# Three attention layers in one kernel: the layer norm's row arithmetic moved from VectorE to GpSimd

## The chip, the cores and the metric

The kernel runs on one core of a Trainium2 chip. The metric is the device time of one execution in microseconds (us); the figure for a kernel is the median of its runs. The engines are TensorE (PE in the profile, PEld its weight loads), VectorE (DVE), ScalarE (ACT), GpSimd (POOL) and SyncE (SP), which issues the transfers. Each engine works through its own list of instructions in order and waits on semaphores.

## The reference

16 sequences of 256 rows by 256 features pass three attention layers with 16 heads of 16 features. Layers 0 and 1 belong to one block, layer 2 with its own projections to a second one. Cut to what matters:

```python
# block one: layers 0 and 1, then a feed-forward part
mask0 = 1.0 - jnp.all(x == 0, axis=2, keepdims=True)
z  = _mha(x, x, Wq1, Wk1, Wv1, mask0, causal=True)         # out * mask0
x1 = _layernorm(x + z, ln1_g, ln1_b)                       # (x-m)/sqrt(v+EPS)*g + b
mask1 = 1.0 - jnp.all(x1 == 0, axis=2, keepdims=True)
z  = _mha(x1, context, Wq2, Wk2, Wv2, mask1, causal=False) # out * mask1
x2 = _layernorm(x1 + z, ln2_g, ln2_b)
z  = jnp.maximum(x2 @ fc1_w.T + fc1_b, 0.0) * mask0
z  = (z @ fc2_w.T + fc2_b) * mask0
x3 = _layernorm(x2 + z, ln3_g, ln3_b)
# block two: layer 2, keys masked by key_value_mask
q, k, v = x3 @ Wq.T + bq, ctx @ Wk.T + bk, ctx @ Wv.T + bv
out = softmax(q k^T / 4, masked) v @ Wo.T + bo
y  = _layernorm(x3 + out, ln_gamma, ln_beta)
```

So there are four layer norms for each sequence: after layer 0, after layer 1, after the feed-forward part, and at the end.

## The kernel before

**Units and slots.** A unit is one layer of one sequence. Four sequences form a group; a group has 12 units: four of layer 0, four of layer 1, four of layer 2, and four groups follow one another (48 units). The work is a pipeline over slots: in slot s, unit s gets its queries and keys, unit s-1 its row maxima, units s-2 and s-3 their scores and values, unit s-3 its division, residual and norm, and unit s-4 (layer 1 only) its feed-forward part. Slot numbers are counted modulo 12 in what follows: slots 0 to 3 make queries and keys of layer 0, 4 to 7 of layer 1, 8 to 11 of layer 2. A norm of layer 0 falls in slots 3 to 6, one of layer 1 in slots 7 to 10, one of layer 2 in slots 11 to 14, a feed-forward norm in slots 8 to 11.

**Steps.** A slot has 16 steps, one for each head. In each step TensorE makes the scores of one head of unit s-1 for the row maxima (L682 to L688), VectorE reduces them (L1014, L1017), TensorE makes the scores of a head of the unit before (L714 to L720), and ScalarE takes their exponential (L871). Every other task stands at a step in the table TASKS (L74 to L94), a list written out in the source: (task, how many slots after the unit's own, layers). `slot_tasks` turns it into one order, and every engine runs the tasks that it has a part in, in that order. So the order in TASKS is the order of the waits on each engine.

**Queries and keys.** TensorE makes them in PSUM (q_a, q_b, k_a, k_b), ScalarE writes them to SBUF as f32 (`qk`) and rounded to f16 (`hl`, first part; L846 to L855), GpSimd subtracts the two to get the low f16 part (`low_part`, L466 to L471). SyncE then sends both parts through a scratch in DRAM into a stacked tile (`make_stack`, L356 to L382): keys and queries each go out when their low part is there, then all come back, then a row of biases follows: for layers 0 and 1 the length bias that VectorE counts in step 11 (`count`), for layer 2 a key bias from DRAM. The first maxima of the next slot wait for that stack (L676).

**Division, residual, norm.** VectorE divides the attention output (`divide`, step 6), adds the masked product to the rows (`plus_x`, L1042), takes mean and variance (`norm`, step 8, or 13 for layer 2), GpSimd takes the reciprocal root (`root`, L482), VectorE writes (y - mean) * rstd into `xn` (`scaled`, L1079, at a later step), and two things go on from there: TensorE transposes `xn` (`x_T`, `ffn_T`) and ScalarE applies gain and bias per feature while it copies the transpose (L878), and GpSimd applies gain and bias in the row layout for the next residual (`gained`, L490).

**Feed-forward part** of unit s-4: fc2 in steps 0 and 1, residual in 1, norm in 3, scaling in 4, transpose in 6; queries of layer 2 follow in step 7 of the same slot.

## Time and profile before

| | us |
|---|---|
| median of 3 runs | 1321.84 (1321.63 to 1328.21) |
| span of the profiled execution (first to last instruction) | 1339.7 |
| TensorE busy | 1138.4 (85%) |
| VectorE busy | 858.7 (64%) |
| ScalarE busy | 702.9 (52%) |
| GpSimd busy | 433.5 (32%) |

The profiled execution is another one than the timed runs; its span is the only time it has. Busy time is the union of an engine's instructions; waiting counts as idle. The largest groups are ScalarE's exponentials (420.8 us), VectorE's maxima (342.8 and 139.0 us), and TensorE's score and value products (L688, L736 and L720, some 210 to 218 us each). GpSimd's groups are the low parts (L470, 96 of 1.185 us), gain and bias (L500, L507), and the roots (L488, 64 of 0.702 us). TensorE's mean granted clock is 0.898, where 1 is 2.4 GHz and 0.5 is 1.2 GHz.

### The profile page before, as it was taken

What the parts mean: (1) busy time and instruction counts of PE and PEld (TensorE: products, weight loads), DVE (VectorE), ACT (ScalarE), POOL (GpSimd) and SP (SyncE); (2) the same over time, 40 slices, a digit from 0 to 9 for tenths busy, and PEclk for the clock granted to TensorE, in tenths of its full rate; (3) what the DMA queues carried; (4) which work ended last, traced back from release to release, by engine and by line L of the source; (5) the groups of instructions that cost most, each with busy time, mean ns of one, the idle gap of its engine ahead of it and who ended that gap; (6) DMA issues with size and microseconds to landing.
All of it is one profiled execution on the core that took longest, in us unless ns stands there. A gap on an engine that the chain in (4) does not pass through costs nothing.

```text
span 1339.7 us, 26407 instructions
## 1 busy us (share of the span) xinstructions
PE 1138.4 (85%) x10112; PEld 787.9 (59%) x10112; DVE 858.7 (64%) x1948; ACT 702.9 (52%) x1400; POOL 433.5 (32%) x377
## 2 busy tenths in 40 slices
PE   4789988888879979887997989988899888888885
PEld 2566656665557656555565765655566666555643
DVE  3656776765546766776554776766666657677652
ACT  2445555664445555655453555655465455566553
POOL 2223333432222333443222333443232233334311
PEclk8888889997889888999787988999899889899977
DMA  6542332234432332234333342243335324322310
GB/s 197 143 77 65 74 71 49 57 70 85 93 90 65 83 69 49 56 69 83 72 88 82 71 89 49 57 85 60 72 80 120 80 57 81 64 49 57 74 27 21
DMA packets 94671, 99.80 MB, mean 74 GB/s; under 512 B 11669, under 2 KB 82117, under 8 KB 94405
## 3 DMA queue, kind: packets, MB, share of 16 engines
q1 hardware_dynamic: 94536, 98.00, 34.3%
q8 instruction: 86, 1.41, 0.5%
q14 instruction: 49, 0.39, 0.1%
HBM read 67.87 MB, written 29.37 MB: 73 GB/s over the span
## 4 chain that ended last, share of the span: by engine, by line
PE 47%; DMA 19%; DVE 15%; issue 4%; DVEq 4%; SPq 3%; POOL 2%; ACT 2%; ACTq 2%; PEld 1%; POOLq 0%; PEldq 0%
PE pj L579 11%; DMA stack<-len_bias 9%; PE po L736 8%; DMA stack<-key_bias 6%; PE pj L587 5%; PE mb L688 5%; PE eb L720 4%; DVE rowmax L1017 4%; PE pj L746 4%; DMA qk_scratch<-hl 4%; DVEq L947 3%; SPq L374 2%; DVE xn L1083 2%; DVE keep L980 2%; ACTq L856 2%
## 5 line engine op out<-in xcount | busy, mean ns | idle before, releaser
L871 ACT ACTIVATE probs<-eb 128x512 f32<-128x512 f32 (+1 forms) x768 | 420.8, 563 | 476.0 <-PE eb L720 268.6
L1017 DVE TENSOR_REDUCE rowmax<-mb 128x2 f16<-128x512 f32 x512 | 342.8, 692 | 193.7 <-PE mb L688 184.9
L688 PE MATMUL mb<-stack 65*128 65x256 f16 x1024 | 214.2, 293 | 81.4 <-DMA stack<-key_bias 32.6
L1014 DVE TENSOR_REDUCE blockmax<-mb 128x3 f16<-128x384 f32 x256 | 139.0, 555 | 127.5 <-PE mb L685 124.3
L736 PE MATMUL po<-probs,vt 128*32 128x256 f32 x3072 | 217.6, 406 | 1.0 <-ACT probs L871 1.0
L470 POOL TENSOR_TENSOR hl<-qk,hl 128x512 f16<-128x512 f32 x96 | 113.7, 1185 | 320.5 <-ACTq L856 320.3
L720 PE MATMUL eb<-stack 66*128 66x256 f16 x1024 | 209.5, 288 | 2.7 <-ACT probs L871 1.9
L688 PEld LDWEIGHTS mb<-stack 65*128 65x128 f16 x1024 | 86.5, 102 | 169.8 <-DVE rowmax L1017 68.8
L488 POOL TENSOR_TENSOR rstd<-var_eps,minus_half 128x2 f32<-128x2 f32 x64 | 44.9, 702 | 325.4 <-DVE var_eps L1058 325.2
L736 PEld LDWEIGHTS po<-probs,vt 128*32 128x32 f32 x3072 | 86.2, 117 | 81.9 <-issue 46.9
L720 PEld LDWEIGHTS eb<-stack 66*128 66x128 f16 x1024 | 101.5, 104 | 28.1 <-ACT probs L871 10.1
L682 PE MATMUL mb<-stack 65*128 65x128 f16 x256 | 60.4, 236 | 57.9 <-DMA stack<-len_bias 35.8
L579 PE MATMUL pj<-xT,w_sb 128*128 128x256 f32 x384 | 105.6, 414 | 0.0
L579 PEld LDWEIGHTS pj<-xT,w_sb 128*128 128x128 f32 x384 | 75.2, 211 | 10.8
L682 PEld LDWEIGHTS mb<-stack 65*128 65x128 f16 x256 | 26.1, 102 | 89.6 <-DMA stack<-len_bias 39.6
L517 POOL TENSOR_TENSOR ctxm<-ctx_hl,mrow 128x1024 f16<-128x1024 f16 x16 | 34.2, 2136 | 136.7 <-ACTq L889 136.7
L500 POOL TENSOR_TENSOR x<-xn,rows_sb 128x512 f32<-128x512 f32 x48 | 61.0, 1271 | 53.1 <-DVEq L1087 53.1
L684 PE MATMUL mb<-stack 65*128 65x256 f16 x256 | 75.9, 296 | 0.0
L714 PE MATMUL eb<-stack 66*128 66x256 f16 x256 | 75.3, 294 | 0.3 <-ACT probs L871 0.3
L587 PE MATMUL pj<-x_hl,w_hl 128*128 128x256 f16 x384 | 68.3, 330 | 8.4 <-DVE w_hl L1110 8.4
L876 ACT COPY oT<-po 128x512 f32<-128x512 f32 x96 | 56.4, 588 | 23.0 <-PE po L736 22.8
L507 POOL TENSOR_TENSOR x<-x,rows_sb 128x512 f32<-128x512 f32 x48 | 61.5, 1282 | 6.9
(105 smaller groups left out, 1937.2 us busy)
## 6 DMA issues: line engine op xcount, KB each, us to landing
qk_scratch<-hl SPq DMA_DIRECT2D x96, 256.0 KB, 2.5
stack<-qk_scratch SPq DMA_DIRECT2D x192, 128.0 KB, 4.4
stack<-qk_scratch SPq DMA_DIRECT2D x96, 256.0 KB, 5.3
stage<-in_xT SPq DMA_DIRECT2D x16, 256.0 KB, 5.0
x<-in_x SPq DMA_DIRECT2D x16, 256.0 KB, 2.7
stage<-in_ctxT SPq DMA_DIRECT2D x16, 256.0 KB, 3.0
out_y<-xn SPq DMA_DIRECT2D x16, 256.0 KB, 2.3
rows_sb<-in_rows SPq DMA_DIRECT2D x1, 1408.0 KB, 7.5
```

The costliest lines, as they stand in the source:

```text
L470: pool.tensor_tensor(hl[u % 2][:, side, :, 1], qk[u % 2][:, side], hl[u % 2][:, side, :, 0], ALU.subtract).then_inc(lo_ready, 1)
L579: mm = pe.matmul(dst, lhs(k), rhs(k), start=(k == 0), stop=(k == KT - 1))
L587: mm = pe.matmul(dst, lhs(a, k), rhs(b, k), start=(n == 0), stop=(n == len(order_of_parts) - 1))
L682: pe.matmul(dst[:, 0:P], st[rws, 0, h, 0:P], st[rws, 1, h, 0:P], start=True, stop=False)
L684: pe.matmul(dst[:, P:3 * P], st[rws, 0, h, P:SEQ], st[rws, 1, h, :], start=True, stop=False)
L688: mm = pe.matmul(dst[:, t * SEQ:(t + 1) * SEQ], st[rws, 0, h, t * P:(t + 1) * P], st[rws, 1, h, :], start=True, stop=True)
L714: pe.matmul(dst[:, 0:SEQ], st[:, 1, h, 0:P], st[:, 0, h, :], start=True, stop=False)
L720: mm = pe.matmul(dst[:, t * SEQ:(t + 1) * SEQ], st[:, 1, h, t * P:(t + 1) * P], st[:, 0, h, :], start=True, stop=True)
L736: mm = pe.matmul(po[VW * j:VW * (j + 1), g % 2, lo:SEQ], vt[u % VTILES][:, t, HG * g + j, :], pr[:, j, t * SEQ:t * SEQ + SEQ - lo], start= ...
L871: act.activation(probs[g % 2][:, h % HG, 0:cols_used], eb[n % 2][:, 0:cols_used], ACT.Exp, scale=SCALE).then_inc(probs_ready, 1)
L1014: dve.tensor_reduce(blocks[:, h, :], src[:, 0:3 * P].rearrange("p (b t) -> p b t", b=3), AX_X, ALU.max).then_inc(mb_free, 1)
L1017: dve.tensor_reduce(most[:, :, h], src[:].rearrange("p (t k) -> p t k", t=ST), AX_X, ALU.max).then_inc(mb_free, 1)
```

## The change

The residual sum of layers 0 and 1, and for every norm the scaling by mean and root, the gain and the bias become one run of GpSimd instructions in the row layout (`residual` and `norm` on GpSimd). The transposes start from the finished rows, and ScalarE copies them without gain and bias. The row mask multiplies the reciprocal in `divide` instead of the product. For layer 2 ScalarE writes queries and keys as f32 only, and GpSimd makes the f16 part too. The `scaled` tasks go; the transpose of the feed-forward rows moves from step 6 to step 7, and the queries of layer 2 from step 7 to step 8, behind `norm`. The core of the diff, first the table of tasks:

```diff
-    4: [("q_b", 0, (1,)), ("q0", 0, (1,)), ("ffn_scaled", 4, (1,))],
+    4: [("q_b", 0, (1,)), ("q0", 0, (1,))],
...
-    6: [("ffn_T", 4, (1,)), ("o_T", 3, ANY), ("divide", 3, ANY), ("split_x", -1, (0,)), ("k_a", 0, (0,))],
-    7: [("residual", 3, (1,)), ("k_b", 0, (1,)), ("q_a", 0, (2,)), ("q_b", 0, (2,)), ("k_b", 0, (0,)),
-        ("residual", 3, (0,))],
-    8: [("z_T", 3, (2,)), ("norm", 3, (0, 1))],
+    6: [("o_T", 3, ANY), ("divide", 3, ANY), ("split_x", -1, (0,)), ("k_a", 0, (0,))],
+    7: [("residual", 3, (1,)), ("k_b", 0, (1,)), ("ffn_T", 4, (1,)), ("k_b", 0, (0,)), ("residual", 3, (0,))],
+    8: [("z_T", 3, (2,)), ("norm", 3, (0, 1)), ("q_a", 0, (2,)), ("q_b", 0, (2,))],
...
-    10: [("v_b", 0, (2,)), ("wo_a", 3, (2,)), ("take_v", 0, (2,)), ("scaled", 3, (1,)), ("wo_b", 3, (2,)),
-        ("v_a", 0, (1,)), ("scaled", 3, (0,)), ("v_b", 0, (1,)), ("residual", 3, (2,))],
+    10: [("v_b", 0, (2,)), ("wo_a", 3, (2,)), ("take_v", 0, (2,)), ("wo_b", 3, (2,)),
+        ("v_a", 0, (1,)), ("v_b", 0, (1,)), ("residual", 3, (2,))],
```

GpSimd, `low_part`, and the new `residual` and `norm`:

```diff
                     pool.wait_ge(hi_ready, 2 * u + (1 if first else 2))
+                    if layer_of(u) == 2:
+                        pool.tensor_copy(hl[u % 2][:, side, :, 0], qk[u % 2][:, side])
+                        pool.drain()
                     pool.tensor_tensor(hl[u % 2][:, side, :, 1], qk[u % 2][:, side], hl[u % 2][:, side, :, 0],
                                        ALU.subtract).then_inc(lo_ready, 1)
...
+                def residual(u):
+
+                    l, c = layer_of(u), seq_of(u)
+                    if l == 2:
+                        return
+                    pool.wait_ge(z_summed, order.sums[u])
+                    pool.tensor_tensor(y[:], z[:], x_sb[c][:], ALU.add).then_inc(y_ready, 1)
+
+                def norm(u, ffn=False):
+
+                    l, c = layer_of(u), seq_of(u)
+                    gain, bias = ((LN1_G, LN1_B), (LN3_G, LN3_B) if ffn else (LN2_G, LN2_B), (LNF_G, LNF_B))[l]
+                    dst = xn if l == 2 else xf if ffn else x_sb[c]
...
                     pool.wait_ge(var_ready, order.norms[u, ffn])
-                    pool.tensor_tensor(rstd[:], var_eps[:], minus_half[:], ALU.pow).then_inc(rstd_ready, 1)
-
-                def gained(u, ffn=False):
-
-                    l, c = layer_of(u), seq_of(u)
-                    gain, bias = ((LN1_G, LN1_B), (LN3_G, LN3_B) if ffn else (LN2_G, LN2_B), (LNF_G, LNF_B))[l]
-                    dst = xn if l == 2 else x_sb[c]
-                    pool.wait_ge(xn_pool, order.norms[u, ffn])
...
+                    pool.tensor_tensor(rstd[:], var_eps[:], minus_half[:], ALU.pow)
+                    pool.tensor_scalar(negmean[:], meanvar[:, :, 0], -1.0, 0.0, ALU.mult, ALU.add)
+                    pool.drain()
+                    for t in range(ST):
+                        pool.tensor_scalar(dst[:, t, :], y[:, t, :], negmean[:, t:t + 1], rstd[:, t:t + 1],
+                                           ALU.add, ALU.mult)
+                    pool.drain().then_inc(y_free, 1)
+                    pool.tensor_tensor(dst[:], dst[:], by_row(gain), ALU.mult)
                     feeds_ffn = l == 1 and not ffn
                     if feeds_ffn:
 
-                        pool.tensor_tensor(ffn_bias[:], by_row(FC2_B), mask0[:, c, :].unsqueeze(2).broadcast_to([P, ST, DIM]),
+                        pool.tensor_tensor(ffn_base[:], by_row(FC2_B), mask0[:, c, :].unsqueeze(2).broadcast_to([P, ST, DIM]),
                                            ALU.mult)
                     pool.drain()
                     a = pool.tensor_tensor(dst[:], dst[:], by_row(bias), ALU.add)
+                    if l == 2:
+                        a.then_inc(out_ready, 1)
+                        return
+                    a.then_inc(x_normed, 1)
+                    pool.drain()
                     if feeds_ffn:
-                        pool.drain()
-                        a = pool.tensor_tensor(dst[:], dst[:], ffn_bias[:], ALU.add)
-                    a.then_inc(out_ready if l == 2 else row_ready, 1)
+                        pool.tensor_tensor(ffn_base[:], x_sb[c][:], ffn_base[:], ALU.add)
+                    if ffn:
+                        pool.tensor_tensor(x_sb[c][:], xf[:], by_row(BO), ALU.add)
+                    pool.drain().then_inc(row_ready, 1)
```

TensorE, the transpose (that of the feed-forward rows likewise, from `xf`):

```diff
-                    pe.wait_ge(xn_pe, order.inner[u, False])
-                    transposed(bank(u, "x_T"), xn).then_inc(pj_full_act, 1)
+                    pe.wait_ge(x_normed, order.inner[u, False])
+                    transposed(bank(u, "x_T"), x_sb[seq_of(u)]).then_inc(pj_full_act, 1)
```

ScalarE, queries and keys of layer 2, and the copy of a transpose:

```diff
-                        for dst in (f, hi):
-                            for m in range(KT):
-                                a = act.activation(dst[:, m, :], src[:, m * SEQ:(m + 1) * SEQ], ACT.Identity,
-                                                   scale=scale, bias=cols_sb[:, BQ + side, m:m + 1])
+                        for m in range(KT):
+                            a = act.activation(f[:, m, :], src[:, m * SEQ:(m + 1) * SEQ], ACT.Identity,
+                                               scale=scale, bias=cols_sb[:, BQ + side, m:m + 1])
...
-                    for k in range(KT):
-                        a = act.activation(xT_sb[seq_of(u)][:, k, :], src[:, k * SEQ:(k + 1) * SEQ], ACT.Identity,
-                                           scale=cols_sb[:, gain, k:k + 1], bias=cols_sb[:, gain + 1, k:k + 1])
-                    a.then_inc(free, 1)
+                    act.copy(xT_sb[seq_of(u)][:].rearrange("p k s -> p (k s)"), src[:]).then_inc(free, 1)
```

VectorE, `divide`, `norm`, the two residuals:

```diff
+                    if l < 2:
+                        dve.tensor_tensor(rden[:], rden[:], (mask0, mask1)[l][:, c, :].unsqueeze(2).broadcast_to(
+                            [P, ST, HEADS]), ALU.mult)
+                        fence()
...
+                    dve.drain().then_inc(z_ready if l == 2 else z_summed, 1)
 
                 def norm(u):
+
+                    if layer_of(u) < 2:
+                        dve.wait_ge(y_ready, order.sums[u])
+                    stats_of(u)
...
                 def residual(u):
                     l, c = layer_of(u), seq_of(u)
-                    if l == 0:
-                        plus_x(z, mask0, c)
-                    elif l == 1:
-                        dve.wait_ge(row_ready, order.inner[u - GROUP, False])
-                        plus_x(z, mask1, c)
...
+                    if l < 2:
+                        return
...
                 def ffn_residual(u):
 
                     src, free = full(u, "fc2")
                     dve.wait_ge(row_ready, order.inner[u, False])
-                    plus_x(src[:].rearrange("p (t d) -> p t d", t=ST), mask0, seq_of(u)).then_inc(free, 1)
-
-                def scaled(u, ffn=False):
-
-                    dve.wait_ge(rstd_ready, order.norms[u, ffn])
+                    after_y(order.norms[u, True])
                     for t in range(ST):
-                        a = dve.tensor_scalar(xn[:, t, :], y[:, t, :], meanvar[:, t, 0:1], rstd[:, t:t + 1],
-                                              ALU.subtract, ALU.mult)
-                    if layer_of(u) < 2:
-                        a.then_inc(xn_pe, 1)
-                    dve.drain().then_inc(xn_pool, 1)
+                        a = dve.scalar_tensor_tensor(out=y[:, t, :], in0=src[:, t * DIM:(t + 1) * DIM],
+                                                     scalar=mask0[:, seq_of(u), t:t + 1], in1=ffn_base[:, t, :],
+                                                     op0=ALU.mult, op1=ALU.add)
+                    a.then_inc(free, 1)
```

The feed-forward residual adds `ffn_base` (rows plus masked bias) from GpSimd, and `after_y` waits until GpSimd has read the `y` of the norm before (`y_free`).

## Rows read from the trace of the kernel before

**Rows 1.** The page: busy time (us, share of span, instructions), chain by engine.
```profile
PE 1138.4 (85%) x10112; PEld 787.9 (59%) x10112; DVE 858.7 (64%) x1948; ACT 702.9 (52%) x1400; POOL 433.5 (32%) x377
...
PE 47%; DMA 19%; DVE 15%; issue 4%; DVEq 4%; SPq 3%; POOL 2%; ACT 2%; ACTq 2%; PEld 1%; POOLq 0%; PEldq 0%
```

**Rows 2.** Chain of waits, 725 to 880 us: start us, length us, what.
```profile
791.13 0.42 DVE z L1035
...
794.16 0.43 DVE stats L1053
...
796.99 0.32 DVE xn L1083
...
857.55 0.88 DVE y L1045 x2
...
869.02 1.17 POOL hl L470
...
874.56 5.88 DMA stack<-key_bias
```

**Rows 3.** Timeline, TensorE, 852.6 to 881: start us, length us, instruction, idle before.
```profile
880.48 0.39 PE L688 MATMUL mb<-stack 65*128 65x256 f16 x2 [0.75 <-DMA stack<-key_bias]
```

**Rows 4.** Timeline, GpSimd, the same stretch.
```profile
869.02 1.16 POOL L470 TENSOR_TENSOR hl<-qk,hl 128x512 f16<-128x512 f32 x1 [2.78 <-ACTq L856]
870.48 0.70 POOL L488 TENSOR_TENSOR rstd<-var_eps,minus_half 128x2 f32<-128x2 f32 x1 [0.29 <-DVE var_eps L1058]
...
874.24 1.04 POOL L504 TENSOR_TENSOR ffn_bias<-rows_sb,mask 128x512 f32<-128x512 f32 x1
875.43 1.27 POOL L507 TENSOR_TENSOR x<-x,rows_sb 128x512 f32<-128x512 f32 x1
```

**Rows 5.** Timeline, VectorE, the same stretch.
```profile
860.88 0.17 DVE L1058 TENSOR_SCALAR var_eps<-meanvar 128x2 f32<-128x2 f32 x1
...
866.05 0.76 DVE L1035 TENSOR_TENSOR z<-pj,rden 128x256 f32<-128x256 f32 x2
...
869.08 0.75 DVE L1053 BATCH_NORM_STATS2 stats<-y 128x6 f32<-128x256 f32 x2
...
870.23 0.17 DVE L1058 TENSOR_SCALAR var_eps<-meanvar 128x2 f32<-128x2 f32 x1
```

**Rows 6.** Groups of GpSimd instructions: count | busy us, mean ns | idle before.
```profile
L533 POOL MEMSET vt<- 128x480 f32 x3 | 1.4, 499 | 0.2 <-issue 0.2
L530 POOL MEMSET minus_half<- 128x2 f32 x1 | 0.1, 105 | 0.1
```

**Rows 7.** Instructions on tile xn: ns minimum/median/maximum, first to last start.
```profile
L1083 DVE TENSOR_SCALAR xn<-y,meanvar,rstd x128: 398/406/1237, 89.9 to 1333.9; 128x256 f32<-128x256 f32 x128
```

**Rows 8.** Timeline, all engines, 778 to 804, a slot with a layer-0 norm.
```profile
793.16 1.32 POOL L470 TENSOR_TENSOR hl<-qk,hl 128x512 f16<-128x512 f32 x1 [3.45 <-ACTq L856]
...
799.60 0.66 PE L614 MATMUL pj<-ident,xn 128*128 128x128 f32 x4
...
801.79 0.39 PE L688 MATMUL mb<-stack 65*128 65x256 f16 x2
803.23 0.61 PE L688 MATMUL mb<-stack 65*128 65x256 f16 x2 [0.76 <-DMA stack<-len_bias]
```

**Rows 9.** Timeline, 836 to 853.5, a slot with a layer-1 norm (slot 7).
```profile
846.73 0.61 PE L614 MATMUL pj<-ident,xn 128*128 128x128 f32 x4
...
850.10 0.39 PE L688 MATMUL mb<-stack 65*128 65x256 f16 x2 [0.96 <-DVE rowmax L1017]
```

**Rows 10.** Timeline, TensorE, 725 to 730, the start of slot 3.
```profile
725.28 0.27 PE L682 MATMUL mb<-stack 65*128 65x128 f16 x1 [6.83 <-issue]
```

**Rows 11.** Windows: length, busy time (instructions) by engine, granted clock, DMA share, GB/s.
```profile
907.10:912.50 5.40, 5.40 (x45) 3.65 (x46) 2.76 (x6) 2.75 (x7) 0.00 (x0) 1.00 0.02 6
934.30:939.70 5.40, 5.40 (x33) 2.94 (x34) 1.40 (x2) 1.45 (x3) 0.00 (x0) 0.68 0.01 2
...
725.30:730.70 5.40, 2.96 (x18) 2.01 (x19) 0.56 (x1) 0.87 (x2) 0.00 (x0) 0.50 0.14 41
```

More of the change, by code:

```diff
@@ L69 @@
 (LN1_G, LN1_B, LN2_G, LN2_B, LN3_G, LN3_B, FC2_B, BV, BO, LNF_G, LNF_B) = range(11)
-(FC1_B, BQ, BK, LN1_GT, LN1_BT, LN2_GT, LN2_BT, LN3_GT, LN3_BT) = range(9)
+(FC1_B, BQ, BK) = range(3)
 ANY = (0, 1, 2)
@@ L170, in __init__ @@
                         self.jobs[u, name].count = self.by_engine[engine]
+                if task == "divide" and layer_of(u) < 2:
+                    self.sums[u] = len(self.sums) + 1
                 if task in ("norm", "ffn_norm"):
@@ L480, in split, with by_row @@
                     pool.drain().then_inc(stage_free, 1)
-                def root(u, ffn=False):
-                    if layer_of(u) == 2 and seq_of(u):
+                def residual(u):
[8 more added lines that the diff above has]
+                    dst = xn if l == 2 else xf if ffn else x_sb[c]
+                    def by_row(n):
+                        return rows_sb[:, n, :].unsqueeze(1).broadcast_to([P, ST, DIM])
+                    if l == 2 and c:
@@ L523, in steps_of @@
                         "q_b": lambda u: low_part(u, 0), "k_b": lambda u: low_part(u, 1),
-                        "norm": root, "scaled": gained, "mask_row": masked_context,
-                        "ffn_norm": lambda u: root(u, True), "ffn_scaled": lambda u: gained(u, True)}
+                        "residual": residual, "norm": norm, "mask_row": masked_context,
+                        "ffn_norm": lambda u: norm(u, True)}
             pool.memset(stack[0][MASK_ROW:STACK_ROWS, 1], 1.0).then_inc(rows_set, 1)
@@ L775, in ffn_T @@
                 def ffn_T(u):
-                    pe.wait_ge(xn_pe, order.inner[u, True])
-                    transposed(bank(u, "ffn_T"), xn).then_inc(pj_full_act, 1)
+                    pe.wait_ge(x_normed, order.inner[u, True])
+                    transposed(bank(u, "ffn_T"), xf).then_inc(pj_full_act, 1)
                 def z_T(u):
@@ L1037, in divide, with stats_of @@
                                           ALU.mult).then_inc(free, 1)
-                    fence()
-                    if layer_of(u) == 2:
-                        dve.sem_inc(z_ready, 1)
-                def plus_x(src, mask, c):
-                    for t in range(ST):
-                        a = dve.scalar_tensor_tensor(out=y[:, t, :], in0=src[:, t, :], scalar=mask[:, c, t:t + 1],
-                                                     in1=x_sb[c][:, t, :], op0=ALU.mult, op1=ALU.add)
-                    return a
+                    dve.drain().then_inc(z_ready if l == 2 else z_summed, 1)
                 def norm(u):
+                    if layer_of(u) < 2:
+                        dve.wait_ge(y_ready, order.sums[u])
+                    stats_of(u)
+                def stats_of(u):
                     fence()
@@ L1061, in residual, with after_y @@
                     l, c = layer_of(u), seq_of(u)
-                    if l == 0:
-                        plus_x(z, mask0, c)
-                    elif l == 1:
-                        dve.wait_ge(row_ready, order.inner[u - GROUP, False])
-                        plus_x(z, mask1, c)
-                    else:
-                        dve.wait_ge(row_ready, order.inner[u - GROUP, True])
-                        src, free = full(u, "wo")
-                        dve.tensor_tensor(y[:], src[:].rearrange("p (t d) -> p t d", t=ST), x_sb[c][:],
-                                          ALU.add).then_inc(free, 1)
+                    if l < 2:
+                        return
+                    dve.wait_ge(row_ready, order.inner[u - GROUP, True])
+                    src, free = full(u, "wo")
+                    after_y(order.norms[u, False])
+                    dve.tensor_tensor(y[:], src[:].rearrange("p (t d) -> p t d", t=ST), x_sb[c][:],
+                                      ALU.add).then_inc(free, 1)
+                def after_y(n):
+                    if n > 1:
+                        dve.wait_ge(y_free, n - 1)
                 def ffn_residual(u):
@@ L1100, in steps_of @@
                         "take_v": take_v, "maxima": maxima, "divide": divide, "residual": residual, "norm": norm,
[L1101 removed]
+                        "ffn_residual": ffn_residual, "ffn_norm": stats_of, "row_mask": row_mask}
             dve.memset(stack[0][MASK_ROW:STACK_ROWS, 0], 1.0).then_inc(rows_set, 1)
@@ L1123, in _ @@
             dve.wait_ge(rest_in, 16 * REST)
-            dve.tensor_tensor(rows_sb[:, LN3_B, :], rows_sb[:, LN3_B, :], rows_sb[:, BO, :], ALU.add)
-            fence()
             with dve.Fori(0, LAST_GROUP):
@@ L1174 @@
         "cols": np.stack([a.reshape(KT, P) for a in
-                          [given[l0 + "fc1_b"], by_row(given[l1 + "bq"]), by_row(given[l1 + "bk"])]
-                          + [given[l0 + n] for n in ("ln1_g", "ln1_b", "ln2_g", "ln2_b", "ln3_g", "ln3_b")]]).transpose(2, 0, 1),
+                          [given[l0 + "fc1_b"], by_row(given[l1 + "bq"]), by_row(given[l1 + "bk"])]]).transpose(2, 0, 1),
         "ident": np.eye(P, dtype=np.float32),
```

32 lines of the change are left out of this document (17 added, 15 removed).

## The prediction

> **What bounds the kernel now.** I read the busy shares first, then the chain of waits over four slots, then the timelines of single slots. By the chain over the whole run the kernel is bound by no engine alone: TensorE carries 47% of it, transfers 19%, VectorE 15%, GpSimd 2% [rows 1]. The reader is to see that GpSimd stands on the chain with little time, although it is busy for 32% of the span; what it costs depends on where it stands.
>
> A slot is called here by its number modulo 12. In a third-layer slot (8 to 11) the chain is one serial row from end to end [rows 2]: the feed-forward residual (857.55), its reciprocal root on GpSimd, the normalised rows, their transpose and the queries on TensorE, the low part of the queries on GpSimd (869.02 to 870.18), then the scratch transfer and the stack transfers (the last from 874.56). TensorE's first maxima of the next slot wait for that transfer and start at 880.48 [rows 3]. So from the end of the query's low part to the next slot pass 880.48 - 870.18 = 10.3 us, and whatever delays that low part lengthens the slot one for one. In a slot with a first-layer norm (3 to 6) the chain runs through VectorE: attention output (791.13), statistics (794.16), scaling (796.99), and so on to the length bias, whose transfer comes last [rows 2].
>
> **The change, part by part.** The order of the tasks on GpSimd decides. In slots 8, 9 and 10 its list is now: feed-forward norm (whole), low part of the keys, residual sum, norm of the second layer (whole), low part of the queries. GpSimd works in order, so the queries' low part now waits for both norms. Before, only roots (0.70 us) stood in front of it, and the gain and bias steps stood behind it [rows 4].
>
> Prices. From rows: root 0.70; two-input 128x512 step 1.27, the masked bias 1.04; an instruction behind a drain starts 0.14 us later than back to back (875.43 less 874.24 and 1.04, about 0.15) [rows 4]; the queries' or keys' subtraction 1.16 [rows 4]; statistics and variance 1.4, from 869.08 to 870.40 with a fence ahead of them [rows 5]. No row shows three forms, so I bound them. The scaling of 128x256 with one tensor input: from below a memset, 0.499 us for 480 columns, so 0.27 for 256 [rows 6]; from above the full 1.27 of a step of 512 columns with two inputs. I take 0.50, since by column that two-input step would give 0.64 and one input should cost less. The cast of 128x512: between 0.53 (memset by column) and 1.16 (a subtraction that writes the same f16 tile); I take 0.75. The negated mean of 128x2: between 0.10 (memset [rows 6]) and 0.70 (the root); I take 0.20. None can be below nothing: each is an instruction that was not there on this engine.
>
> One norm on GpSimd from its variance to the normed rows is then 0.08 signal + 0.70 + 0.20 + 0.14 + 2 x 0.50 + 0.14 + 1.27 + 0.14 + 1.27 = 4.94 us. What it replaces on VectorE is two scalings of 0.41 (median; up to 1.24 [rows 7]), and the transposes no longer start from rows without gain and bias.
>
> GpSimd bears on this by a rule of the Trainium skill too, "GPSIMD Engine Reference", section "Engine selection": there an operation with one input runs at roughly line rate on this engine, one with two inputs about twice slower than on VectorE. As an estimate from that page (1.2 GHz, a column per cycle) a scaling would take 0.21 and the cast 0.43; the added time below would shrink by some 38 us, to about 1486 us. No row before shows a one-input operation that reads on this engine.
>
> Slots 8 to 10, followed in the one that starts at 852.6. Variance ends at 861.05 [rows 5], feed-forward rows are normed at 861.05 + 4.94 = 866.0; drain, the addition of the output bias (1.27), drain: 867.5; keys: cast, drain, subtraction 0.75 + 0.14 + 1.16: 869.6; residual sum 1.27 (its input is long there: attention output ends at 866.81 [rows 5]): 870.9; VectorE's statistics 1.4: 872.3; the second-layer norm with the masked bias and the addition for the feed-forward base: 4.94 + 1.04 + 0.14 + 1.27 + 0.14 = 7.5: 879.8; queries: 2.05: 881.8. Before it was 870.18: the slot is longer by 11.6 us. ScalarE drops two casts there (about 0.8 us), which is no gain, since the queries are there well before GpSimd comes to them. VectorE stands still from the end of its step-8 maximum to 870.9; behind it are the maxima from step 9 on, and TensorE waits for these at step 11. That lies beside the GpSimd chain: TensorE's transpose of the second norm comes at about 878, and its 6 us of remaining work end before 892, when the stack lands.
>
> Slot 11 has the feed-forward norm but no second-layer norm: from 869.6 the input split (1.16 and drain) and the queries' 2.05 give 872.9, so +2.8.
>
> Slots 3 to 6: the residual sum stands behind the keys' low part, which ends at 793.16 + 1.32 = 794.48 [rows 8], while the attention output is there at about 791.9, two halves of 0.42 after 791.13 [rows 2]. Sum 795.8, statistics to 797.2 instead of 795.5 (794.16 and 1.32 as in rows 5): 1.7 later. VectorE no longer has the scaling (0.32 and 0.41 [rows 2, 7]) and a fence of about 0.32, so the length bias is 0.65 later. The normed rows come at 797.2 + 4.94 = 802.1; TensorE took them at 799.60 [rows 8]. After the transpose (0.66) two steps of 0.6 follow, the second at 801.79 before, so TensorE ends at 804.0 where the next slot began at 803.23 [rows 8]: +0.8. In slot 3 the value matmuls stand behind the transpose as well: +1.5. Together 3.9.
>
> Slot 7: the sum is first on GpSimd and free to run: 842.4; variance 843.8, normed rows (with the masked bias) at 849.8; the transpose was at 846.73, and TensorE had a pause of 0.96 at 850.10 that takes up a part [rows 9]: +2.0.
>
> TensorE's clock. Slots 9, 10 and 11 would start after TensorE stood still for some 7 us. A slot that started behind a wait of 6.83 us [rows 10] ran its first 5.4 us at 0.50 (1.2 GHz) where others ran at 1.00 (2.4 GHz). A third-layer slot at 0.68 did 33 matmuls there and one at 1.00 did 45 [rows 11]; the missing 12 at 5.4/45 = 0.12 are 1.4 us. That is the lower bound; the upper is 4.3, TensorE's work up to the feed-forward residual once more at half speed. I take 2.3 us for each of three slots, nearer to the row of the same kind of slot.
>
> Slots 0 to 2 only exchange VectorE for GpSimd behind the critical row: 0. The mask in the reciprocal adds one small operation and a fence beside it: 0. The end of the kernel: 0.
>
> Sum per group of four sequences: 3.9 + 2.0 + 3 x 11.6 + 2.8 + 3 x 2.3 = 50.4; four groups: 202 us. The profiled span is 1339.7, 17.9 over the median of the runs; with the change it would be 1541. On the median: 1321.8 + 202 = 1524 us.
>
> **Rivals.**
> (a) The new forms cost their upper bounds (1.27, 1.16, 0.70) and the clock 4.3: slots 8 to 10 16.5 each, slot 11 5.7, slots 3 to 7 together 16, clock 12.9: 84 per group, 1658 us. For it: the root of two columns takes 0.70, so a fixed part can be large. Against: memsets of two columns take 0.10. At the lower bounds (0.27, 0.53, 0.10, clock 1.4) the same sum is 10.0 each, 1.8, 3.1 and 4.2: 39 per group, 1478 us.
> (b) The place in front of the queries does no harm, because the transfers behind them have slack; then slots 8 to 10 lose 2.8 like slot 11: 4 x (5.9 + 4 x 2.8) = 68, 1390 us. Against it: the transfer is what the next slot waits for [rows 2, 3].
> (c) Faster: VectorE's relief decides. In slots 3 to 6 its chain loses the residual (0.88 as at 857.55) and the scaling with its fence (1.05); if the sum on GpSimd were ready when VectorE comes to the statistics, 1.9 us in each of four slots and 0.9 in slot 7 would go: 34 us, 1288 us. It decides from the point where GpSimd is free at the end of the division; the keys' low part ends 2.6 us after that [rows 8].
> (d) No change: the sum hidden everywhere, 1322 us; nothing in the rows speaks for it.
>
> **How the numbers follow.** Forecast 0.78, (a) 0.08, (b) 0.07, (c) 0.04, (d) 0.03. The time is the forecast's, 1524 us. Its own bounds are 1478 and 1658; the range is 1450 to 1610, since the ends don't come together above, and some of (b) may come in part below. About half a per cent is what a measurement of this kernel can tell from no change. Faster 0.04, same 0.03, slower 0.93.
>
> **What would show it.** In slots 8 to 10 GpSimd's list shows two whole norms ahead of the queries' subtraction, which ends some 29 us after the slot's start (before: 17.6); the next slot starts 10 us after it; these slots take about 38 to 41 us, slot 11 about 32, slots 0 to 2 as before. The chain's share of GpSimd rises from 2% to over 15%. TensorE's clock is 0.50 at the start of slots 9 to 11. Forecast wrong if the queries' subtraction ends before the second norm's steps, or if slots 8 to 10 last under 34 us.

## The result, and the profile after

The changed kernel takes 1522.8 us in the median of four runs (1511.6 to 1539.1), the kernel before 1322.7 beside it: 1.146 times as long, with an interval of 1.137 to 1.156. All ratios here are worked out from the runs in the faster of the two states that executions of this kernel show, so they are not the quotients of the two medians. Timed again in another set of runs it was 1.156 [1.148, 1.164]. The kernel before came out at 1322.7, 1334.9 and 1331.9 us in the three sets of runs used here, so kernels of different sets are compared by their ratios to it. The profiled execution of after took 1511.55 us, with a span of 1509.8; the profiled execution of before had 1339.7, which is some 17 over its median. So the two profiles differ by 170, the medians by 200.

The page of the changed kernel, busy time and chain by engine, as [rows 1] of before:

```profile
PE 1198.1 (79%) x10112; PEld 823.5 (55%) x10112; DVE 788.1 (52%) x1787; ACT 665.1 (44%) x1288; POOL 592.4 (39%) x649
...
PE 32%; issue 27%; POOLq 15%; POOL 10%; DMA 7%; DVE 3%; ACT 2%; SPq 2%; ACTq 1%; PEld 1%; DVEq 1%; PEldq 0%
```

VectorE lost 70.6 us of work and GpSimd gained 158.9. GpSimd is still the least busy of the four, but on the chain it went from 2% to 25% if the time of its sequencer (POOLq: drains and waits between its instructions) is counted, and from 2% to 10% without it. These shares are rough: 27% of the chain ("issue") is time in which an engine waited for nothing that the profile shows. The reader is to see how little the busy share says: the bound is not GpSimd's total, but mainly one stretch in three slots of twelve.

Mean length of the slots by kind, worked out from the first maxima of each slot in both traces (three or four slots of a kind, us):

| slot | 3 | 4 | 5 | 6 | 7 | 8 | 9 | 10 | 11 | 0 | 1 | 2 |
|---|---|---|---|---|---|---|---|---|---|---|---|---|
| before | 26.9 | 24.7 | 25.6 | 25.6 | 25.2 | 27.4 | 26.7 | 27.8 | 27.7 | 29.5 | 25.9 | 29.7 |
| after | 28.1 | 23.5 | 25.8 | 24.4 | 28.2 | 38.6 | 40.7 | 41.3 | 33.2 | 28.6 | 23.9 | 28.2 |
| after, timed again | 28.3 | 23.4 | 26.3 | 25.6 | 29.0 | 38.8 | 41.2 | 41.6 | 33.0 | 28.9 | 25.5 | 29.4 |

Slots 7 to 11 lost 3.0 + 11.2 + 14.0 + 13.5 + 5.5 = 47.2 us per group of four sequences, 189 in four groups. That is more than the 170 by which the two profiles differ: slots 0 to 6 are a little shorter together.

A slot 8 of the changed kernel that starts at 569.63 us shows why. Timeline of GpSimd (start, length, instruction, idle before it and what ended that), as [rows 4] of before:

```profile
578.14 0.70 POOL L511 TENSOR_TENSOR rstd<-var_eps,minus_half 128x2 f32<-128x2 f32 x1 [14.59 <-DVE var_eps L1079]
578.82 0.19 POOL L512 TENSOR_SCALAR negmean<-meanvar 128x2 f32<-128x2 f32 x1
579.19 1.11 POOL L515 TENSOR_SCALAR xf<-y,negmean,rstd 128x256 f32<-128x256 f32 x2 [0.17 <-issue]
580.48 1.26 POOL L518 TENSOR_TENSOR xf<-xf,rows_sb 128x512 f32<-128x512 f32 x1 [0.18 <-issue]
581.88 1.26 POOL L525 TENSOR_TENSOR xf<-xf,rows_sb 128x512 f32<-128x512 f32 x1
583.30 1.26 POOL L534 TENSOR_TENSOR x<-xf,rows_sb 128x512 f32<-128x512 f32 x1 [0.16 <-issue]
584.74 0.61 POOL L476 CAST hl<-qk 128x512 f16<-128x512 f32 x1 [0.17 <-issue]
585.49 1.16 POOL L478 TENSOR_TENSOR hl<-qk,hl 128x512 f16<-128x512 f32 x1
586.61 1.27 POOL L496 TENSOR_TENSOR y<-z,x 128x512 f32<-128x512 f32 x1
589.38 0.70 POOL L511 TENSOR_TENSOR rstd<-var_eps,minus_half 128x2 f32<-128x2 f32 x1 [1.50 <-DVE var_eps L1079]
...
595.53 1.26 POOL L532 TENSOR_TENSOR ffn_base<-x,ffn_base 128x512 f32<-128x512 f32 x1 [0.16 <-issue]
596.96 0.61 POOL L476 CAST hl<-qk 128x512 f16<-128x512 f32 x1 [0.17 <-issue]
597.72 1.16 POOL L478 TENSOR_TENSOR hl<-qk,hl 128x512 f16<-128x512 f32 x1
```

From 578.14 to 598.88 GpSimd has one pause worth the name, the 1.50 us for VectorE's statistics. The whole feed-forward norm stands ahead of the keys' low part (585.49), the residual sum and the whole second norm stand between it and the queries', and the queries' low part (the last line) ends 29.25 us after the slot's start, where it was 17.6 before. SyncE's queue behind it, with the time that each issue waited:

```profile
586.68 12.61 SPq L367 DMA_DIRECT2D qk_scratch<-hl  x2
599.33 3.47 SPq L379 DMA_DIRECT2D stack<-qk_scratch  x6
```

The scratch transfer of the queries waits the 12.61 us for that low part. TensorE in the same slot, as [rows 3] of before:

```profile
583.20 0.66 PE L638 MATMUL pj<-ident,xf 128*128 128x128 f32 x4 [2.28 <-POOL xf L525]
...
595.42 1.11 PE L638 MATMUL pj<-ident,x 128*128 128x128 f32 x4 [4.25 <-POOL x L525]
...
608.10 0.61 PE L712 MATMUL mb<-stack 65*128 65x256 f16 x2 [6.15 <-DMA stack<-key_bias]
```

It waits twice for rows from GpSimd and then 6.15 us for the transfers, where it was 0.75 [rows 3]. 608.10 - 598.88 = 9.2 us pass from the low part to the next slot. VectorE waits too (start, length, idle before), as [rows 5]:

```profile
580.85 0.94 DVE L1055 TENSOR_TENSOR rden<-rden,mask 128x32 f32<-128x32 f32 x1
...
587.98 0.75 DVE L1074 BATCH_NORM_STATS2 stats<-y 128x6 f32<-128x256 f32 x2 [3.17 <-POOL y L496]
```

Windows of 5.4 us at the starts of slots 8 to 11 (stretch: length, TensorE's busy time and matmuls, granted clock, DMA share, GB/s), as [rows 11]:

```profile
569.63:575.03 5.40, 5.27 (x45) 1.00 0.02 5
608.10:613.50 5.40, 5.40 (x31) 0.57 0.01 2
648.22:653.62 5.40, 5.40 (x26) 0.50 0.02 5
689.28:694.68 5.40, 5.40 (x26) 0.50 0.01 2
```

Slot 8, which follows on a slot without a long pause, starts at 2.4 GHz; slots 9 to 11, each behind a pause of TensorE of some 6 us, have a mean granted clock of 0.50 to 0.57 there (0.50 is 1.2 GHz) and get through 26 to 31 matmuls instead of 45. In the kernel before, the starts of slots 8 to 11 of the same group (527.08 to 609.27) all had 1.00 and 45 matmuls.

### The profile page after: what moved, and what is told of

Its sections match the earlier page's. It is cut to its first block, busy times and chain, and to the rows that moved or that the text cites. A ratio compares the mean times of both kernels' runs of the same rounds, so it can differ in the third digit from the quotient of the medians.

```text
span 1509.8 us, 26625 instructions
## 1 busy us (share of the span) xinstructions
PE 1198.1 (79%) x10112; PEld 823.5 (55%) x10112; DVE 788.1 (52%) x1787; ACT 665.1 (44%) x1288; POOL 592.4 (39%) x649
## 3 DMA queue, kind: packets, MB, share of 16 engines
q1 hardware_dynamic: 94536, 97.99, 29.7%
## 4 chain that ended last, share of the span: by engine, by line
PE 32%; issue 27%; POOLq 15%; POOL 10%; DMA 7%; DVE 3%; ACT 2%; SPq 2%; ACTq 1%; PEld 1%; DVEq 1%; PEldq 0%
PE po L760 5%; PE pj L611 5%; PE pj L603 5%; POOL hl L478 4%; DMA stack<-len_bias 4%; POOLq L530 4%; PE mb L712 3%; POOLq L524 3%; POOLq L535 3%; PE eb L744 3%; POOL y L496 3%; PE pj L770 2%; POOLq L513 2%; POOLq L517 1%; DMA stack<-key_bias 1%
## 5 line engine op out<-in xcount | busy, mean ns | idle before, releaser
L712 PE MATMUL mb<-stack 65*128 65x256 f16 x1024 | 225.7, 307 | 100.4 <-DMA stack<-key_bias 82.8
L760 PE MATMUL po<-probs,vt 128*32 128x256 f32 x3072 | 228.2, 422 | 1.0 <-ACT probs L894 1.0
L744 PE MATMUL eb<-stack 66*128 66x256 f16 x1024 | 221.2, 302 | 2.1 <-ACT probs L894 1.9
L712 PEld LDWEIGHTS mb<-stack 65*128 65x128 f16 x1024 | 94.6, 106 | 186.6 <-DMA stack<-key_bias 87.2
L603 PE MATMUL pj<-xT,w_sb 128*128 128x256 f32 x384 | 124.3, 472 | 1.3 <-ACT xT L904 1.2
L744 PEld LDWEIGHTS eb<-stack 66*128 66x128 f16 x1024 | 107.2, 108 | 28.3 <-ACT probs L894 5.0
L706 PE MATMUL mb<-stack 65*128 65x128 f16 x256 | 59.7, 233 | 60.2 <-DMA stack<-len_bias 26.3
L603 PEld LDWEIGHTS pj<-xT,w_sb 128*128 128x128 f32 x384 | 89.0, 249 | 19.4 <-ACT xT L904 5.2
L1074 DVE BATCH_NORM_STATS2 stats<-y 128x6 f32<-128x256 f32 x128 | 48.2, 419 | 76.2 <-POOL y L496 73.0
L638 PE MATMUL pj<-ident,x 128*128 128x128 f32 x128 | 27.4, 351 | 76.0 <-POOL x L525 76.0
L904 ACT COPY xT<-pj 128x512 f32<-128x512 f32 x48 | 28.1, 586 | 117.1 <-PE pj L638 117.1
L738 PE MATMUL eb<-stack 66*128 66x256 f16 x256 | 75.3, 294 | 0.0
L706 PEld LDWEIGHTS mb<-stack 65*128 65x128 f16 x256 | 25.8, 101 | 90.5 <-issue 34.5
L708 PE MATMUL mb<-stack 65*128 65x256 f16 x256 | 74.6, 291 | 0.0
L541 POOL TENSOR_TENSOR ctxm<-ctx_hl,mrow 128x1024 f16<-128x1024 f16 x16 | 34.2, 2138 | 100.1 <-ACTq L909 100.1
```

The source lines that it names most:

```text
L603: mm = pe.matmul(dst, lhs(k), rhs(k), start=(k == 0), stop=(k == KT - 1))
L706: pe.matmul(dst[:, 0:P], st[rws, 0, h, 0:P], st[rws, 1, h, 0:P], start=True, stop=False)
L708: pe.matmul(dst[:, P:3 * P], st[rws, 0, h, P:SEQ], st[rws, 1, h, :], start=True, stop=False)
L712: mm = pe.matmul(dst[:, t * SEQ:(t + 1) * SEQ], st[rws, 0, h, t * P:(t + 1) * P], st[rws, 1, h, :], start=True, stop=True)
L738: pe.matmul(dst[:, 0:SEQ], st[:, 1, h, 0:P], st[:, 0, h, :], start=True, stop=False)
L744: mm = pe.matmul(dst[:, t * SEQ:(t + 1) * SEQ], st[:, 1, h, t * P:(t + 1) * P], st[:, 0, h, :], start=True, stop=True)
```

## The experiments

Theory: the loss is the place of two whole norms in GpSimd's list ahead of the queries' low part in slots 8 to 10, plus the clock that TensorE loses in the pauses; what GpSimd does elsewhere costs next to nothing. Against it stood: that the new work as such is the price, wherever it stands; that each part taken back gives its share and the shares add up; and that the clock is only a sign of the pauses. The first four kernels are the changed kernel with one edit each, then come the changed kernel as it is and the one with three edits; the last two start from the kernel before.

**The queries ahead of the second norm.**

```
-    8: [("z_T", 3, (2,)), ("norm", 3, (0, 1)), ("q_a", 0, (2,)), ("q_b", 0, (2,))],
+    8: [("z_T", 3, (2,)), ("q_a", 0, (2,)), ("q_b", 0, (2,)), ("norm", 3, (0, 1))],
```

> Queries of layer 2 ahead of the norm in step 8, everything else as in the changed kernel. Theory (the place in GpSimd's list is the price): in the slot that starts at 569.6 of the changed kernel the queries' subtraction would follow the residual sum (ends 587.9) and end at 589.8 instead of 598.9, 9.1 us earlier. The second norm is then 1.9 later, its rows at 597.3 instead of 595.4, and TensorE has 6.5 us of work behind its transpose, so the slot ends by TensorE at about 604 instead of 608.1: 4.2 us less in each of slots 8 to 10, and 2.3 less in 9 to 11 because TensorE no longer stands still before them. 4 x (3 x 4.2 + 3 x 2.3) = 78: 1445 us (1420 to 1470). Rival A (the amount of GpSimd work is the price, not its place): 1523. Rival B (the place is the whole price, nothing takes its place): 9.1 x 12 + 28 = 137 less, 1386.

Measured: 1436.9 us, 1.080 [1.072, 1.087]. Nothing was taken from GpSimd (592.0 us busy instead of 592.4), only one task was put ahead of another, and 0.066 to 0.076 of the time of before came back, close to half of the loss. Slots 8 to 10 take 33.5, 34.9 and 34.2. Slots 9 to 11 start at a granted clock of 1.00 here (45 or 46 matmuls in their first 5.4 us, in the last three groups), as TensorE no longer stands still for 6 us ahead of them, so the clock's share of these starts is in what came back. GpSimd in the slot that starts at 589.28:

```profile
609.17 0.61 POOL L476 CAST hl<-qk 128x512 f16<-128x512 f32 x1 [1.86 <-ACTq L879]
609.93 1.16 POOL L478 TENSOR_TENSOR hl<-qk,hl 128x512 f16<-128x512 f32 x1
611.04 0.70 POOL L511 TENSOR_TENSOR rstd<-var_eps,minus_half 128x2 f32<-128x2 f32 x1
...
615.77 1.26 POOL L525 TENSOR_TENSOR x<-x,rows_sb 128x512 f32<-128x512 f32 x1
```

and TensorE:

```profile
617.08 1.12 PE L638 MATMUL pj<-ident,x 128*128 128x128 f32 x4 [4.38 <-POOL x L525]
```

The queries' low part now ends 21.8 us after the slot's start instead of 29.25, and the slot is no longer ended by the transfer: TensorE works to its end, 624.10. The slot is still some 8 us longer than a slot 9 of before. Windows over that slot and over one of before (length, TensorE's busy time and matmuls, granted clock, DMA share, GB/s):

```profile
554.20:580.79 26.59, 23.01 (x195) 1.00 0.30 61
589.39:624.20 34.81, 27.85 (x196) 0.80 0.23 46
```

For the same work TensorE is busy 4.8 us longer, as its clock is low for a time behind its waits for the rows of the two norms (2.28 and 4.38 us; 0.51 in the 5.4 us from 617.08), and it stands still 3.4 us longer. Over all slots 8 to 10 the mean is 3.4 us of slower matmuls and 3.6 us of waiting. So the order is worth what the theory says, with the same amount of work on GpSimd; the other half of the loss is not explained by that place, and another wait of the same list is late next.

**The f16 part of queries and keys on ScalarE again.**

```
-                    if layer_of(u) == 2:
-                        pool.tensor_copy(hl[u % 2][:, side, :, 0], qk[u % 2][:, side])
-                        pool.drain()
...
+                        for dst in (f, hi):
+                            for m in range(KT):
+                                a = act.activation(dst[:, m, :], src[:, m * SEQ:(m + 1) * SEQ], ACT.Identity,
...
```

> The f16 part of queries and keys of layer 2 made by ScalarE again, order as in the changed kernel. Theory (one serial GpSimd chain in slots 8 to 11): two casts of 0.61 with a drain of 0.14 leave the chain, 1.5 us in each of slots 8 to 10, about 1 in slot 11: 22 less, 1500 us. Rival (the casts are hidden beside ScalarE's copies): 1523.

Measured: 1495.3 us, 1.120 [1.110, 1.130]. Slots 8 to 10 take 37.1, 39.5 and 40.1: 1.5, 1.2 and 1.2 shorter. Two casts of 0.61 with a gap of 0.15 each are 1.5. So of what is taken from GpSimd's list ahead of the queries' low part, 1.2 to 1.5 of 1.5 us come back: close to one for one.

**The residual sum of layers 0 and 1 on VectorE again.**

```
-                    pool.wait_ge(z_summed, order.sums[u])
-                    pool.tensor_tensor(y[:], z[:], x_sb[c][:], ALU.add).then_inc(y_ready, 1)
...
+                        dve.tensor_tensor(y[:], z[:], x_sb[c][:], ALU.add)
```

> Residual sum of layers 0 and 1 on VectorE again (mask still in the reciprocal), order as in the changed kernel. Theory: the statistics no longer wait for GpSimd; in slots 8 to 10 the second norm starts when the keys' low part ends (586.65 instead of 589.38 in the slot at 569.6), 2.7 less in each, 33 together; slots 3 to 6 lose the 1.7 us by which the sum was late, of which about 1 counts: 16. 1475 us (1460 to 1495). Rival (VectorE's sum, with two inputs in SBUF, is blocked by GpSimd's instructions and comes no earlier): 1515 to 1525.

Measured: 1475.8 us, 1.109 [1.101, 1.117]. VectorE in the slot that starts at 594.10:

```profile
610.13 0.68 DVE L1082 TENSOR_TENSOR y<-z,x 128x512 f32<-128x512 f32 x1
```

and GpSimd, from the end of the first norm to the second root:

```profile
610.12 1.83 POOL L530 TENSOR_TENSOR x<-xf,rows_sb 128x512 f32<-128x512 f32 x1 [0.16 <-issue]
...
612.87 1.16 POOL L476 TENSOR_TENSOR hl<-qk,hl 128x512 f16<-128x512 f32 x1
614.12 0.70 POOL L507 TENSOR_TENSOR rstd<-var_eps,minus_half 128x2 f32<-128x2 f32 x1
```

On VectorE the sum takes 0.68 where GpSimd takes 1.27, and, more than that, the root follows the keys' low part at once: the statistics are made while GpSimd is at other work. In the changed kernel 589.38 - 586.65 = 2.73 us lie between the same two instructions. VectorE's sum has a price of its own: GpSimd's addition that starts beside it takes 1.83 instead of 1.27. Slots 8 to 10 are shorter by 1.9, 1.9 and 2.8, slots 3 to 6 by 2.2 together; slot 7 is longer by 1.9. These come to 28 us in four groups, where 49 were expected, so that the total met the 1475 is in part chance: slots 0 to 2 were 2.9 us per group shorter too and slot 11 0.9 longer, for which the theory has no reason.

**TensorE kept at work in the pause.** 40 matmuls of no use at the end of slots 8 to 10:

```
+                    if h == 0 and layer_of(u) == 2 and seq_of(u) < 3:
+                        pe.wait_ge(mb_free, n - 1)
+                        for _ in range(40):
+                            pe.matmul(mb[n % 2][:, 0:SEQ], ident16[:], w_hl[:, 0, 0, 0, :], start=True, stop=True)
```

> 40 extra matmuls of 128x256 (result unused) on TensorE at the end of slots 8 to 10, in the pause before the next slot's first maxima. Theory (TensorE's low clock after the pause is part of the price): granted clock 1.00 at the start of slots 9 to 11, the feed-forward residual 5.3 us after the slot's start instead of 7.4 to 8.9, 2.5 less in each of 12 slots: 1493 us (1480 to 1505). Rival (the chain does not feel TensorE's clock there): 1523, or more if the extra matmuls end after the stack has landed.

Measured: 1485.3 us, 1.114 [1.106, 1.123], with nothing taken from any list. The windows at the starts of slots 8 to 11:

```profile
562.95:568.35 5.40, 5.27 (x46) 1.00 0.02 5
601.57:606.97 5.40, 5.39 (x32) 0.68 0.01 2
641.87:647.27 5.40, 5.39 (x33) 0.68 0.01 2
682.40:687.80 5.40, 5.40 (x45) 1.00 0.01 2
```

TensorE before the slot at 601.58:

```profile
595.11 4.53 PE L702 MATMUL mb<-w_hl,ident 128*128 128x256 f16 x40
601.58 0.39 PE L716 MATMUL mb<-stack 65*128 65x256 f16 x2 [1.94 <-DMA stack<-key_bias]
```

The useless matmuls leave a pause of 1.94 us instead of 6, and the clock is at 0.68 to 1.00 instead of 0.50 to 0.57. So the clock is a cause of its own: by the ratios 0.032 to 0.042 of the time of before came back (1.146 and 1.156 against 1.114), 43 to 55 us, and not yet all that it costs, as two of the three windows are still at 0.68. How much of that is the starts of slots 9 to 11 is less sure: by the profiles 4.8 us per group came back there, 19 in all, where the forecast had put down 28; slots 0 to 2 were 3.0 per group shorter and slots 6 and 7 some 3.5 longer. Whether these are the clock carried over or only the difference between two executions is open.

**The changed kernel once more**, in a second set of runs, for the comparison with the next three:

> The changed kernel once more, beside the others of this call. The ratio to the kernel before should be 1.146 within 0.010; a lower one would mean that the ratios of the first four experiments have to be read against a smaller loss.

Measured: 1532.1 us, 1.156 [1.148, 1.164]; its slots are in the table above.

**Order, f16 part and sum together** (the three edits above in one kernel).

> The three edits of the first experiments together: queries ahead of the norm, the f16 parts on ScalarE, the sum on VectorE; the norms stay on GpSimd. Theory (with the queries ahead, slots 8 to 10 end by TensorE, which waits for the second norm's rows): the sum and the casts bring these rows 1.6 earlier than with the order alone, so 1.6 in each of 12 slots, 1 in slots 3 to 6 and 0.7 in slot 11: 38 us less than the order alone (ratio 1.080), ratio 1.05 (1.04 to 1.06). Rival (the three gains add up, since they are independent): 1.146 - 0.066 - 0.026 - 0.037 = 1.017.

Measured: 1404.2 us, 1.061 [1.053, 1.069]. This is outside what I expected (1.04 to 1.06) by a little, and far from what adding up the three gains would give (1.017). Slots 8 to 10 take 34.0, 34.1 and 33.0, against 33.5, 34.9 and 34.2 with the order alone: 1.5 us shorter together, where 4.8 were expected. More of what the other two edits gave is in slots 3 to 6, 97.8 us together against 104.5 with the order alone. GpSimd in a slot that starts at 572.80:

```profile
592.38 1.15 POOL L473 TENSOR_TENSOR hl<-qk,hl 128x512 f16<-128x512 f32 x1 [2.99 <-ACTq L872]
593.50 0.70 POOL L504 TENSOR_TENSOR rstd<-var_eps,minus_half 128x2 f32<-128x2 f32 x1
...
598.21 1.26 POOL L518 TENSOR_TENSOR x<-x,rows_sb 128x512 f32<-128x512 f32 x1
```

and TensorE:

```profile
599.52 1.12 PE L630 MATMUL pj<-ident,x 128*128 128x128 f32 x4 [4.67 <-POOL x L518]
```

The variance of the second norm is there at 589.83, but the norm stands behind the queries' low part, which waits 2.99 us for ScalarE. What the shorter list gains, GpSimd now spends standing still, and TensorE waits 4.67 us, about as long as with the order alone (4.38). In the two orders tried, either the queries wait for the norm or the norm for the queries.

**Only the last norm on GpSimd.** The kernel before, with the scaling of layer 2's norm on GpSimd too, where its root, gain and bias already stood, and all else as it was (POOLED lists the layers; the lines behind it stand in VectorE's `scaled`):

```
+POOLED = (2,)
...
+                    if pooled(u, ffn):
+                        return
```

> The kernel before, with only the last norm (layer 2, slots 11 to 14) scaled by GpSimd. Theory (that norm stands beside the chain, and the shorter slots 0 to 2 of the changed kernel come from TensorE's clock in that execution): ratio 1.000 (0.993 to 1.005). Rival (VectorE's relief shortens slots 0 to 2 by the 1.2 us read there): 0.988.

Measured: 1327.1 us, 0.9954 [0.9903, 1.0005]. GpSimd, one such norm:

```profile
644.82 0.70 POOL L503 TENSOR_TENSOR rstd<-var_eps,minus_half 128x2 f32<-128x2 f32 x1 [8.00 <-DVE var_eps L1093]
...
648.54 1.27 POOL L538 TENSOR_TENSOR xn<-xn,rows_sb 128x512 f32<-128x512 f32 x1
656.50 1.16 POOL L485 TENSOR_TENSOR hl<-qk,hl 128x512 f16<-128x512 f32 x1 [6.70 <-ACTq L887]
```

Five us of GpSimd work, with 8.00 us of idle time before and 6.70 after it: nothing else in its list is held up. New in it are the negated mean and the two scalings, 1.3 us for each of 16 norms (453.2 us busy instead of 433.5). VectorE has 14.2 us less to do (844.5 instead of 858.7), and that moves the time by no more than this measurement can tell from nothing.

**The norms of layers 0 and 2 on GpSimd**, the sum on VectorE:

```
-POOLED = (2,)
+POOLED = (0, 2)
```

> As the one before, and the norm of layer 0 (slots 3 to 6) scaled by GpSimd too, its residual sum still on VectorE. Theory: VectorE's chain in these slots loses the scaling and a fence (1.05 us), the rows for the transpose come about 1 later than before but TensorE has a pause there: 0 to 1 us less in each of 16 slots, ratio 0.985 to 1.000. Rival (TensorE waits for GpSimd's rows as in the changed kernel): 1.01.

Measured: 1336.7 us, 1.0044 [0.9997, 1.0091], a little over what was expected (0.985 to 1.000). With half of the norms (32 of 64) scaled on GpSimd its list has 41 us more than before (474.6 us busy), and that costs 0.9% at most by the interval. The changed kernel gave it 158.9 us more; its price sits in the rest of that, the norms of layer 1 and of the feed-forward part with the residual sums and the f16 parts, which this version leaves off GpSimd; in the profile of this version slots 3 to 6 and 8 to 11 are within 2 us of before. None of the versions beats the kernel before by more than its measurement can tell.

## Why the prediction was right, and where it was not

**The order on GpSimd: right.** Two norms stand ahead of the queries' low part. Followed from the slot's start, with the forecast taken back to the start of its slot at 852.6:

| us after the slot's start | forecast | measured |
|---|---|---|
| feed-forward variance | 8.45 | 8.5 |
| feed-forward rows normed | 13.4 | 13.5 |
| keys' low part ends | 17.0 | 17.0 |
| residual sum ends | 18.3 | 18.3 |
| second variance | 19.7 | 19.7 |
| transpose of the second norm | 25.4 | 25.8 |
| queries' low part ends | 29.2 | 29.25 |
| from there to the next slot | 10.3 | 9.2 |

The sum was 11.6 for the slot, and slots 8, 9 and 10 lost 11.2, 14.0 and 13.5, the last two with the clock. The order experiment shows that close to half of the loss is the place alone, as the amount of work stayed; what stands ahead counts with its amount too, as the f16 part and the sum show. Rival (b), a place that does no harm, is refuted by it, rival (a)'s upper prices by the groups below, and (c) and (d) by slots 7 to 11. One reading of the list before was wrong: not only roots stood ahead of the queries' low part, but also the gain and bias of the feed-forward norm (863.55 to 866.24). That cost nothing, as GpSimd then stood idle for 2.78 us until ScalarE had the queries [rows 4].

**The prices: right in sum, each a little off.** Groups of GpSimd in the changed kernel (count | busy us, mean ns | idle before), against the bounds from [rows 4, 6]:

```profile
L515 POOL TENSOR_SCALAR x<-y,negmean,rstd 128x256 f32<-128x256 f32 x64 | 35.1, 558 | 5.5 <-issue 5.5
...
L476 POOL CAST hl<-qk 128x512 f16<-128x512 f32 x32 | 19.6, 611 | 11.2 <-ACTq L879 6.5 <-issue 4.8
...
L512 POOL TENSOR_SCALAR negmean<-meanvar 128x2 f32<-128x2 f32 x64 | 12.3, 193 | 0.2
```

The scaling took 0.56 (taken: 0.50), the cast 0.61 (0.75), the negated mean 0.19 (0.20), and a gap behind a drain 0.16 to 0.18 (0.14). The scalings were too low by 0.12 per norm and the casts too high by 0.14 each: the errors of the two cancel, which makes the agreement at 29.25 better than the prices were. The Trainium skill, "GPSIMD Engine Reference", section "Engine selection", from which I had estimated 0.21 and 0.43 and 1486 us for the whole, says that operations with one input run at roughly line rate. These two forms do not bear that out (0.56 and 0.61): the measurement decides. By column the scaling (2.2 ns) stands beside the two-input steps (1265 ns for 512 columns, 2.5) and not beside the memset of [rows 6] (1.04).

**TensorE's clock: the mechanism right, the size about right at the starts of slots 9 to 11, but not all of it.** The forecast had 2.3 us for each of these slots. Slots 9 and 10, cold, lost 2.8 and 2.3 more than slot 8, warm; slot 11 lost 5.5, which is 2.7 over the 2.8 forecast for its list. That is 2.6 in the mean by this comparison of slots, while the useless matmuls gave back 4.8 for the three together with the clock only in part restored. The forecast had no low clock behind the shorter waits inside a slot; with the order changed that is 3.4 us in each of slots 8 to 10, as shown above. The forecast's clock of 0.50 at three starts came as 0.57, 0.50 and 0.50.

**Slot 7: too low.** 2.0 forecast, 3.0 and 3.8 measured in two executions. In the first of them TensorE stands still 2.0 us longer in the mean of the four slots, as forecast, and is busy 0.9 longer for the same matmuls, at a granted clock of 0.81 to 0.88 instead of 0.87 to 0.93; that second term was not in the sum.

**Slots 3 to 6: a miss.** Forecast were 1.5 in slot 3 and 0.8 in each of slots 4 to 6. Slot 3 lost 1.2. Slots 4 to 6 lost nothing together (-1.2, +0.2 and -1.2; timed again -1.3, +0.7 and 0.0). The delay of the rows came: TensorE waits 1.8 to 2.3 us for them in each of slots 4 to 6, where it waited for none before. What came with it is that the next slot starts without a wait, as behind this slot 4 (start, length, idle before):

```profile
492.30 0.66 PE L638 MATMUL pj<-ident,x 128*128 128x128 f32 x4 [2.07 <-POOL x L525]
...
494.49 0.63 PE L712 MATMUL mb<-stack 65*128 65x256 f16 x2
```

In the kernel before TensorE ended these slots early and then waited for the length bias. The forecast was read from a slot that ended with such a wait of 0.76 [rows 8]. That is the shortest of the twelve at the ends of slots 4 to 6, which go up to 3.22 and are 1.9 in the mean; the slot just before it ended with this one:

```profile
778.11 0.39 PE L688 MATMUL mb<-stack 65*128 65x256 f16 x2 [2.06 <-DMA stack<-len_bias]
```

In the changed kernel one of the twelve is left (0.69). So the step that failed is "TensorE ends at 804.0 where the next slot began at 803.23: +0.8" as a rule for all three slots. With the mean pause of 1.9 in place of 0.76 the same sum gives some 0.35 less per slot than before, and the mean of the three was 0.7 and 0.2 less in the two executions.

**Slots 0 to 2: not as before in the first profile** (-0.9, -2.0, -1.5), nearly as before in the second (-0.6, -0.4, -0.3). Most of that lies between executions; the rest is open.

**The chain's share of GpSimd** is over 15% only with its sequencer's time (25%); its instructions alone are at 10%. I had not said which I meant.

**The total.** In slots 7 to 11 the forecast had 46.5 us per group and the profile shows 47.2. The 15.6 forecast for slots 3 to 6 in four groups did not come: slots 0 to 6 together were shorter in the profile. That 1524 stands 1 us beside the median is chance: a second set of runs gave 1532, and the terms have errors of both signs.

## What to carry to other kernels

Before work is moved to the engine with the most idle time, write down its list in order for the slot in question and look for the instruction whose result the next slot waits for: what is put ahead of it is paid close to in full, whatever the busy share is, while a step of it in a slot where nobody waits (the scaling of the last norm here) cost nothing that could be measured. A gain from taking such work away ends where the next wait in the list begins, so gains measured one at a time are not to be added. A pause of TensorE was paid twice here, once as the pause and once as the slower clock behind it. And the room that a delay can use up differs from slot to slot: read it from several slots, and not from one.

## What the runs showed of the hardware that I had not expected

- GpSimd's scaling with one tensor input and two scalars per partition takes 0.56 us for 256 columns, per column almost what a step with two tensor inputs takes (1.27 for 512); the cast to f16, also with one input, takes 0.61 for 512, half as much per column.
- VectorE's multiplication of the reciprocal by the mask, 128x32, took 0.19 us in 20 of 32 cases and 0.94 in the 12 of slots 8 to 10. In each of the 12 a two-input GpSimd step had begun some 0.37 before. The one shown (580.85) ends at 581.79, just behind the GpSimd step that began at 580.48; in the kernel with the sum on VectorE it was GpSimd's addition that took 0.56 longer, though by the trace it began 0.01 ahead of VectorE's sum. The Trainium skill, "SBUF — State Buffer", section "SBUF: two separate sides", says that the two engines share a pair of ports, which the one that starts first holds for its whole instruction while the other is blocked, where VectorE reads two inputs from SBUF; the trace agrees for the 12 cases (0.94 instead of 0.19). The forecast's price of nothing for the mask held all the same: VectorE's product ends at 582.63 and GpSimd comes to the sum at 586.61.
- A slot 9 to 11 that TensorE begins after 4.4 to 6.7 us of standing still has a mean granted clock of 0.50 to 0.58 in its first 5.4 us, in all twelve; with the pause cut to some 1.9 us by useless matmuls it had 0.68 to 1.00, and the kernel was shorter by 0.032 to 0.042 of the time of before.
- Behind shorter waits inside a slot the clock falls too: with the order changed, a slot 9 with waits of 2.28 and 4.38 us has a granted clock of 0.80 in the mean, and its 196 matmuls keep TensorE busy for 27.85 us; at 1.00, 195 of them took 23.01.
